# A fused attention and feed-forward kernel: score tiles in visits of three pairs instead of quarters of four, side jobs cut into pieces, and matmuls without a use in idle places

**Profiler page.** One profiled execution on the slowest core, in us unless ns is written; L12 is line 12 of the kernel. 1 busy time (PEld: TensorE's weight loads), 2 busy tenths in 40 slices (PEclk: granted clock), 3 DMA queues, 4 the chain that ended last, 5 costly groups with the idle time before them and its releaser, 6 DMA issues.

```text
span 438.7 us, 7222 instructions
## 1 busy us (share of the span) xinstructions
PE 419.6 (96%) x2511; PEld 175.9 (40%) x2511; DVE 350.8 (80%) x616; ACT 319.4 (73%) x625; POOL 124.0 (28%) x189
## 2 busy tenths in 40 slices
PE   7889999999999999999999999999999999999996
PEld 4436334333443343433443344333443334333343
DVE  2896478898989898888889897988889887889512
ACT  2303477788777887788778887888878877788782
POOL 6052242204350246005340246006340252000100
PEclk9855599999999999999999999999999999999999
DMA  6565143233622353143623453244614343221000
GB/s 170 179 184 146 51 145 110 58 104 129 206 73 70 109 205 116 56 128 132 221 58 88 128 176 104 62 124 132 224 54 116 132 162 87 76 62 31 26 26 25
DMA packets 40720, 49.21 MB, mean 112 GB/s; under 512 B 6654, under 2 KB 23327, under 8 KB 40676
## 3 DMA queue, kind: packets, MB, share of 16 engines
q1 hardware_dynamic: 40684, 48.75, 35.9%
HBM read 27.56 MB, written 20.71 MB: 110 GB/s over the span
## 4 chain that ended last, share of the span: by engine, by line
PE 79%; ACT 7%; DMA 6%; DVE 5%; SPq 2%; issue 1%; POOL 0%; DVEq 0%; POOLq 0%
PE ps_u L262 27%; PE ps_e L238 25%; PE ps_m L227 10%; ACT probs L461 5%; PE ps_side L196 5%; DVE negmax L532 3%; PE ps_side L210 3%; PE ps_e L246 2%; DMA k_scratch<-parts 2%; DMA q_stack<-max_rows 2%; PE ps_side L203 2%; DMA k_stack<-k_scratch 1%; PE ps_side L214 1%; PE ps_side L199 1%; ACT u_sb L423 1%
## 5 line engine op out<-in xcount | busy, mean ns | idle before, releaser
L532 DVE TENSOR_REDUCE negmax<-ps_m 128x1 f32<-128x512 f32 x512 | 325.1, 685 | 56.5 <-PE ps_m L227 55.0
L461 ACT ACTIVATE probs<-ps_e 128x512 f32<-128x512 f32 x512 | 274.6, 601 | 63.7 <-PE ps_e L238 60.7
L227 PE MATMUL ps_m<-k_stack,q_stack 33*128 33x512 f32 x512 | 195.3, 469 | 4.1 <-DVE negmax L532 2.1
L238 PE MATMUL ps_e<-q_stack,k_stack 35*128 35x512 f32 x512 | 189.2, 456 | 8.9 <-ACT probs L461 7.3
L262 PE MATMUL ps_u<-probs,v_ones 128*32 128x512 f32 x1024 | 138.9, 615 | 0.0
L238 PEld LDWEIGHTS ps_e<-q_stack,k_stack 35*128 35x128 f32 x512 | 79.8, 189 | 129.2 <-ACT probs L461 84.9
L227 PEld LDWEIGHTS ps_m<-k_stack,q_stack 33*128 33x128 f32 x512 | 80.6, 192 | 15.5 <-DVE negmax L532 9.8
L656 POOL TENSOR_TENSOR max_parts<-negmax,ones 128x16 fp32r<-128x16 f32 x32 | 7.1, 223 | 163.7 <-DVE negmax L532 163.7
L262 PEld LDWEIGHTS ps_u<-probs,v_ones 128*32 128x32 f32 x1024 | 20.3, 108 | 42.9 <-ACT probs L461 37.4
L646 POOL TENSOR_TENSOR parts<-qk_f,ones 128x512 fp32r<-128x512 f32 x14 | 14.6, 1040 | 63.4 <-ACT qk_f L423 63.4
L423 ACT ACTIVATE max_rows<-ps_e 32x128 f32<-32x128 f32 x32 | 8.5, 267 | 20.1 <-PE ps_e L246 20.1
(11 more groups left out here) (77 smaller groups left out, 221.4 us busy)
## 6 DMA issues: line engine op xcount, KB each, us to landing
q_stack<-q_scratch SPq DMA_DIRECT2D x62, 128.0 KB, 2.4
k_stack<-k_scratch SPq DMA_DIRECT2D x62, 128.0 KB, 2.6
q_scratch<-parts SPq DMA_DIRECT2D x14, 512.0 KB, 3.9
k_scratch<-parts SPq DMA_DIRECT2D x14, 512.0 KB, 3.8
w_sb<-in_w SPq DMA_DIRECT2D x8, 256.0 KB, 3.3
w2T<-in_w2t SPq DMA_DIRECT2D x8, 256.0 KB, 3.6
u_scratch<-u_sb SPq DMA_DIRECT2D x112, 18.0 KB
heads<-u_scratch SPq DMA_DIRECT2D x7, 256.0 KB, 3.3
```

The costliest lines, as they stand in the source:

```text
L227: nc.tensor.matmul(ps_m[:, tile % ROUND, :], rows(q_stack, group, i, M_ROWS)[:, c * P:(c + 1) * P], rows(k_stack, group, i, M_ROWS), start ...
L238: nc.tensor.matmul(ps_e[:, slot % ROUND, :], rows(k_stack, group, i, E_ROWS)[:, c * P:(c + 1) * P], rows(q_stack, group, i, E_ROWS), start ...
L461: nc.scalar.activation(probs[:, quarter % 2, i, :], ps_e[:, slot % ROUND, :], ACT.Exp, scale=float(HD) ** -0.5).then_inc(e_done, 1)
L532: nc.vector.tensor_reduce(negmax[:, group % 2, column:column + 1], ps_m[:, tile % ROUND, :], AX_X, ALU.max, negate=True).then_inc(m_done, 1)
```

**Starting point.**

| what | value |
|---|---|
| time, median of 2 executions | 459.64 us (452.9 and 466.39) |
| the profiled execution: its own time | 440.56 us |
| its span | 438.7 us |
| busy: TensorE matmul | 419.6 us, 96% |
| busy: VectorE | 350.8 us, 80% |
| busy: ScalarE | 319.4 us, 73% |
| mean granted TensorE clock | 0.957 of full speed |
| granted clock, 0 to 10 us / 20 to 56 us / from 60 us on | 1.00 / 0.50 / 1.00 |

**Computes.**

```python
xn = layernorm(x)
q, k, v = (split_heads(xn @ W) for W in (Wq, Wk, Wv))
v_r = einsum('bhnd,sd->bhns', v, rope)
scores = softmax(einsum('bhnd,bhmd->bhnm', q, k) / sqrt(8))
o = einsum('bhnm,bhms->bhns', scores, v_r)
o = einsum('bhnt,ts->bhns', o, rope)
attn = merge_heads(o) @ Wo + bo
h1 = einsum('gmh,goh->gmo', xn, W1) + b1
h2 = einsum('gmo,gho->gmh', h1, W2) + b2
out = x + attn + h2
```

**Modification.** The stream of pairs is cut into visits of three pairs (171 visits in place of 128 quarters). After a visit's pairs come, in this order, at most one PV product, at most one stretch of a side job (one or two pieces beside a PV, up to four without), and the transpose of a group's maxima. The M tiles run 26 tiles ahead instead of 28. Visits with none of the three get six bf16 matmuls of 256 columns whose result nobody reads, and the start gets 51 more of them between its M tiles. The folded weights of the first batch move from the start into the loop (job "w12a"). The exponentials get a third buffer. ScalarE, VectorE, GpSimd and the DMA queue follow the new order; in the queue, the stores of the first group's products, of the output and the load of the feed-forward weights change places with their neighbours.

```diff
-QUARTERS = B * NG * C
-PER_BATCH = NG * C
-LAG = 7
+TILES = B * H * C
+GROUP = GH * C
+PER_BATCH = H * C
 ROUND = 3
+LAG = 26
 WARM = 28
-def e_slot(quarter, i):
-    between = quarter % C >= 2 and quarter // C < B * NG - 1
-    return 1 + (GH * C + 1) * (quarter // C) + GH * (quarter % C) + i + between
+VISITS = -(-TILES // ROUND)
+def first_visit(b):
+    return -(-PER_BATCH * b // ROUND)
+def pv_visit(quarter):
+    return -(-GH * (quarter + 1) // ROUND)
+PV_AT = {pv_visit(quarter): quarter for quarter in range(TILES // GH)}
+def max_visit(group):
+    return (GROUP * (group + 1) - 1 - LAG) // ROUND + 1
+MAX_AT = {max_visit(group): group for group in range(1, B * NG)}
...
+UNTRANSPOSE_AT = [VISITS - 6, VISITS - 4, VISITS - 2]
+PIECES = {"xnT": 1, "q": 4, "k": 4, "v": 4, "w12a": 5, "w12": 5, "out": 4}
+AT_ONCE = {"xnT": (1, 1), "q": (2, 4), "k": (2, 4), "v": (1, 3), "w12a": (1, 3), "w12": (1, 3), "out": (1, 2)}
+OUT_VISIT = 12
+def jobs_of(b):
+    if b == B - 1:
+        return ["out"]
+    return ["xnT", "q", "k", "w12a", "v", "w12"] if b == 0 else ["xnT", "q", "k", "v", "w12", "out"]
...
+def side_plan():
+    plan = {}
+    for b in range(B):
+        v = first_visit(b)
+        for name in jobs_of(b):
+            if name == "out":
+                v = max(v, first_visit(b) + OUT_VISIT)
+            done = 0
+            while done < PIECES[name]:
+                upto = min(PIECES[name], done + AT_ONCE[name][v not in PV_AT])
+                plan[v] = (b, name, done, upto)
+                done, v = upto, v + 1
+        assert v <= first_visit(b + 1)
+    return plan
...
-START = ["xnT", "qd0", "kd0", "q", "k", "qd1", "kd1", "v", "gram", "b1T", "wo2", "w12"]
-START_EVACS = ["xnT", "q", "k", "v", "b1T", "wo2", "w12"]
+START = ["xnT", "qd0", "kd0", "q", "k", "qd1", "kd1", "v", "gram", "b1T", "wo2"]
+START_EVACS = ["xnT", "q", "k", "v", "b1T", "wo2"]
...
-        probs = sb("probs", [P, 2, GH, T], F32)
+        probs = sb("probs", [P, 3, GH, T], F32)
...
+            def keep_warm(bank, count):
+                for _ in range(count):
+                    nc.tensor.matmul(bank[:, 0:2 * P], ones[:, 0:P // 2].bitcast(BF16), ones[:, :].bitcast(BF16),
+                                     start=True, stop=True)
...
                 last.then_inc(pv_done, 1)
             def untranspose(g):
+            def side_pieces(b, name, p0, p1):
                 bank = ps_side[:, :]
+                if p0 == 0:
+                    begin(job(b, name))
+                if name == "xnT":
+                    pe.wait_ge(xn_ready, 4 * b + 8)
+                    last = transpose4(bank, lambda c: xn[:, c, :])
+                if name in ("q", "k"):
+                    last = project(bank, {"q": wq_sb, "k": wk_sb}[name][:, :], b + 1, p0 * P, p1 * P)
+                if name == "v":
+                    for c in range(p0, p1):
+                        last = values(bank, b + 1, c)
+                if name in ("w12a", "w12"):
+                    of = b if name == "w12a" else b + 1
+                    if p0 == 0:
+                        pe.wait_ge(ffn_in, 32 * of + 32)
+                    for c in range(p0, p1):
+                        if c < FC:
+                            w12_chunk(bank, c)
+                        else:
+                            last = bias_sum(bank, of)
+                if name == "out":
+                    if p0 == 0:
                         pe.wait_ge(norm_done, b)
+                    for c in range(p0, p1):
+                        cells = bank[:, c * D:(c + 1) * D]
+                        ffn_chunk(cells, b - 1, c)
+                        last = attention_chunk(cells, c)
+                if p1 == PIECES[name]:
+                    last.then_inc(side_mm, 1)
+            def visit(v):
+                for n in range(ROUND * v, min(TILES, ROUND * (v + 1))):
+                    e_tile(n)
+                    if n + LAG < TILES:
+                        m_tile(n + LAG)
+                if v in PV_AT:
+                    pv(PV_AT[v])
+                if v in SIDE_AT:
+                    side_pieces(*SIDE_AT[v])
+                elif v not in PV_AT and v not in MAX_AT:
+                    begin(jobs_before(v))
+                    keep_warm(ps_side, 6)
+                if v in MAX_AT:
+                    max_transpose(MAX_AT[v])
+                if v in UNTRANSPOSE_AT:
+                    untranspose(UNTRANSPOSE_AT.index(v))
-            def quarter_step(quarter):
-                b, e = quarter // PER_BATCH, quarter % PER_BATCH
-                mq = quarter + LAG
-                for i in range(GH):
-                    e_tile(quarter, i)
-                    if mq < QUARTERS:
-                        m_tile(mq, i)
-                    if i == 1:
-                        middle(b, e)
-                if quarter > 0:
-                    pv(quarter - 1)
-                if quarter % C == 1 and quarter // C + 1 < B * NG:
-                    max_transpose(quarter // C + 1)
...
+            keep_warm(ps_u, 4)
...
+            m_visit(1)
...
+            m_visit(2)
...
+            m_visit(3)
...
-            for i in range(GH):
-                m_tile(2, i)
-            pe.wait_ge(start_split, 2)
...
-            for i in range(GH):
-                m_tile(3, i)
-            for i in range(GH):
-                m_tile(4, i)
+            keep_warm(ps_u, 5)
+            m_visit(4)
+            keep_warm(ps_u, 9)
+            m_visit(5)
+            keep_warm(ps_u, 9)
+            m_visit(6)
+            keep_warm(ps_u, 6)
             pe.wait_ge(direct_done, 4)
-            pe.wait_ge(start_act, evacuated("b1T"))
             max_transpose(0)
-            for i in range(GH):
-                m_tile(5, i)
-            pe.wait_ge(ffn_in, 32)
-            pe.wait_ge(start_act, evacuated("v"))
-            for c in range(FC):
-                w12_chunk(at["w12"], c)
-            bias_sum(at["w12"], 0).then_inc(start_mm, 1)
-            for i in range(GH):
-                m_tile(6, i)
+            m_visit(7)
+            keep_warm(ps_u, 9)
+            m_visit(8)
+            keep_warm(ps_u, 9)
             pe.wait_ge(start_act, len(START_EVACS))
-            for quarter in range(QUARTERS):
-                quarter_step(quarter)
-            pv(QUARTERS - 1)
+            for v in range(VISITS):
+                visit(v)
+            pv(TILES // GH - 1)
...
```

More of the change, by code:

```diff
@@ new lines, in e_slot @@
+def e_slot(n):
+    return 1 + n + sum(ROUND * (v + 1) <= n for v in MAX_AT)
+def max_slot(group):
+    return 0 if group == 0 else e_slot(ROUND * (max_visit(group) + 1)) - 1
+E_SLOTS = [e_slot(n) for n in range(TILES)]
+UNTRANSPOSE_AT = [VISITS - 6, VISITS - 4, VISITS - 2]
[6 more added lines that the diff above has]
+    return ["xnT", "q", "k", "w12a", "v", "w12"] if b == 0 else ["xnT", "q", "k", "v", "w12", "out"]
@@ new lines, in job @@
+def job(b, name):
+    return 6 * b + jobs_of(b).index(name)
+def side_plan():
[12 more added lines that the diff above has]
+    return plan
@@ L70, in build, with jobs_before @@
+SIDE_AT = side_plan()
+def jobs_before(v):
+    return max([job(b, name) + 1 for u, (b, name, _, upto) in SIDE_AT.items() if u < v and upto == PIECES[name]],
+               default=0)
+START = ["xnT", "qd0", "kd0", "q", "k", "qd1", "kd1", "v", "gram", "b1T", "wo2"]
+START_EVACS = ["xnT", "q", "k", "v", "b1T", "wo2"]
 def build(nc, x, wq, wk, wv, wo, bo, w1, b1, w2t, b2, rope16, headmask, identity, wd, lomask, edge, out):
@@ L169, in max_column, with max_tile @@
             return GH * C // 2 * (i % 2) + C * (i // 2) + c
+        def max_tile(m):
+            t = m % GROUP
+            return m // GROUP, 2 * (t // 8) + (t % 2 ^ 1), t % 8 // 2
         start_bank = {"xnT": ps_side[:, :], "qd0": ps_e[:, 0, :], "kd0": ps_e[:, 1, :], "q": ps_side[:, :],
-                      "k": ps_u[:, :], "qd1": ps_e[:, 2, :], "kd1": ps_e[:, 0, :], "v": ps_side[:, :],
-                      "gram": ps_e[:, 1, :], "b1T": ps_e[:, 2, :], "wo2": ps_u[:, :], "w12": ps_side[:, :]}
+                      "k": ps_e[:, 2, :], "qd1": ps_e[:, 0, :], "kd1": ps_e[:, 1, :], "v": ps_side[:, :],
+                      "gram": ps_e[:, 2, :], "b1T": ps_side[:, :], "wo2": ps_e[:, 2, :]}
         last_cells = [ps_e[:, 0, 0:D], ps_e[:, 1, 0:D], ps_e[:, 2, 0:D], ps_side[:, 0:D]]
@@ L215, in attention_chunk, with m_tile, e_tile @@
                                         start=False, stop=True)
-            def m_tile(mq, j):
-                tile, group, i, c = GH * mq + j, mq // C, j ^ 1, mq % C
-                if mq % C == 0 and j == 0 and group > 0:
+            def keep_warm(bank, count):
+                for _ in range(count):
+                    nc.tensor.matmul(bank[:, 0:2 * P], ones[:, 0:P // 2].bitcast(BF16), ones[:, :].bitcast(BF16),
+                                     start=True, stop=True)
+            def m_tile(m):
+                group, i, c = max_tile(m)
+                if m % GROUP == 0 and group > 0:
```

(196 more changed lines are left out.)

8 lines of the change are left out of this document (1 added, 7 removed).

**Forecast.** The prediction took the loop to be bound by TensorE, VectorE close behind, with TensorE at the lower clock from 20 to 56 us. 440.6 - 12 - 8 = 420, put at 423 us for remaining low-clock time, between 406 and 446.

**Outcome.** Slower: a run takes 4.5% more time than it did.

The changed kernel takes 474.54 us (median of 11 executions, 460.39 to 487.08). The kernel before, measured again beside it, takes 448.60 us (median of 10, 439.41 to 470.14). The ratio is 1.045, with a 95% interval of 1.031 to 1.059: slower, where 423 us was forecast.

A forecast was written before the change was run, and what follows sets the result against it.

The forecast's parts named there:

- the clock term: Start of the loop: 9 to 10 us from the stretch at 37 to 57 us, perhaps 3 more earlier; about -12 us.
- strongest way to slower: In the loop: all 31 groups wait 1.5 us for maxima, VectorE runs dry, clock falls; about 475 us; slower given 0.04.
- The forecast that the loop gains 8 us: Pairs in the loop: four stretches of three replace six of two, 17 us less over 512 pairs; half kept, -8.
- VectorE's 1.95 us: Loop visits without side work: VectorE needs 1.95 us for a visit, so they fall to that floor and no further.
- The fear that the maxima would come late: In the loop: maxima have one to two and a half visits before their E tile; put inside the halved gain.
- Its reading that the maxima had left TensorE idle for 0.88 us before: Loop of the kernel before: two quarters between maxima and E tile already left TensorE 0.88 us idle once.

**Why the prediction was wrong.**

The main cause of the loss is one transfer. The change moved the first batch's folded weights into the loop and, with them, the load of the second batch's feed-forward weights, to 64 us. TensorE waited 4.2 us for it, the clock fell to 1.2 GHz during the wait, and it stayed there for 51 us; from 70 us on TensorE had no idle time in them. With that load alone issued earlier, the median fell from 471.3 to 446.5 us on the same chip; near the fastest executions it then took 1.012 of the kernel before (interval 1.001 to 1.024).

- **The forecast that 12 us come back from the clock** took only the start into account: it said that added matmuls would keep the clock up where it fell, for a stretch at 0.50 from 19 to 57 us. They didn't: in both traces of the changed kernel the clock fell at 18 to 19 us all the same. The stretch did end sooner there, at 39 us, but that isn't a gain to count on. Three traces with the early load and the same start ended it at 54, 50 and 49 us, one without the added matmuls at 49 us, and the kernel before with only the load moved, its start unchanged, at 46 us.
- **The step that failed** is the clock term, "the matmuls added to the start should keep the clock up where it fell at 20 us. Sum: about -12": it priced the clock as something that the change could only improve. In its place the low time grew, which cost some 23 us (below). The prediction named a fall of the clock only as part of its strongest way to slower, tied to waits for the maxima, and left the moved load out of the sum. That load stood in the change, with the wait for the first batch's job ahead of it. The test was to be had from the numbers of before: the load was now to be issued behind the stack's reload, which stood at 68 to 70 us there, and it would take 3.3 to 3.6 us to land; the first matmul that needs it stood at 66.9 us.
- **What time at the lower clock costs** can be read from the executions, each of which has a span and a mean granted clock; the time at the lower clock is 2 x span x (1 - mean clock). Over 20 executions of the kernel before, a straight line through span against time at the lower clock gives 425.3 us at none and 0.38 us for each us; over 18 of the changed kernel 427.1 and 0.42; over 10 with the early load 424.7 and 0.41. So at full clock the kernels would lie within 3 us of each other, an extrapolation, since no execution had less than 21 us at the lower clock; and none of them would reach the 423 us of the forecast. They differ in the median time at the lower clock: 49 us before, 107 us after, 50 us with the early load. 58 us more at about 0.4 are 23 us, most of the 27.5 us between the median spans of these executions before and after (444.3 and 471.8 us). That slower executions of the kernel before spend longer at the lower clock, as the prediction supposed, is borne out by its line. The Trainium skill, TensorE: Matmul & The Clock Gate, section Terms, puts the penalty at the low time times the part of the clock that is held back. By that, an estimate would be 0.5 for each us; the lines here give 0.38 to 0.42, and the measurement decides.
- **The forecast that the loop gains 8 us** failed too; a group of 16 pairs takes 12.23 us at full clock in both kernels. The saving from fewer changes of work is there, in the size forecast: three pairs take 0.91 us undisturbed, where two took 0.67. But the work is spread unevenly over the visits. After one with a PV the next stretch of pairs took 0.96 us, after one without a PV 1.40 us. The prediction said that short visits would fall to VectorE's 1.95 us and kept half of the gain for that; nothing was left. With VectorE reading half of each row, a group took 11.85 us, so VectorE's part is 0.39 us of the 0.9 us lost per group. The rest isn't shown by a run of its own. The trace of the changed kernel has four stretches in twelve groups that wait for the maxima; they are 3.1 us longer than four undisturbed ones, 0.26 us for a group. What is left, some 0.2 us, is likely ScalarE's, by the waits of the weight loads.
- **The fear that the maxima would come late** was right in kind and small in size: TensorE waited nine times for them, 4.5 us in all, against three times and 1.4 us before. The way to slower that the prediction named put 1.5 us on each of 31 groups. Its reading that the maxima had left TensorE idle for 0.88 us before was wrong: that was a weight load's idle time, at 214.90 us, and the PV of 1.06 us that began at 213.86 us ran until then.
- **The fillers**, the added matmuls whose result nobody reads, seem to help the clock, though not in the start. Without any of them, and with the load issued early, four executions all had 116 to 123 us at the lower clock and took 469 to 472 us; with them seven of ten had 77 us or less, and the others 101 to 138. Which of them matter, those in the start or those in the visits, wasn't separated.
- **What stays open:** of four traces with the early load (one with VectorE reading half rows, one without fillers), two show the clock falling at 65.6 and 67.5 us all the same, behind waits of 0.8 and 0.7 us; in the others it held there behind waits of 0.7 us. So a fall can follow a short gap, and nothing in the traces told which gap it would follow; other falls in the loop, in six of the eight traces, had no late load near them. That the late load matters rests on the executions: no execution of the changed kernel had less than 65 us at the lower clock, while six of ten with the early load had 51 us or less, and the kernel before went down to 21. With the late load put into the kernel before, the fall behind the hole came in the one trace taken, but two of four executions had only 51 and 56 us at the lower clock. So the load is shown to cost the changed kernel some 25 us at the median; that its gap alone lowers the clock each time isn't shown.

**What to carry to other kernels.**

When a change moves a job out of the start, follow the buffers that it reads: the load that overwrites them moves with it, and it must have landed before the first instruction that needs it. A gap in TensorE's work is to be priced with the clock that it may lose, and not with its own length: here one gap of 4 us was followed by 51 us at the lower clock, at about 0.4 some 20 us. Equal counts of pairs helped this kernel only where the rest of the visit was as long as what the engines behind it needed; the visits without a PV gave back what the others saved.

**What the hardware showed that I had not expected.**

After the hole the clock stayed at 0.50 while TensorE was busy for 47.00 of 47 us. In five traces a low stretch began between 65 and 68 us, three times in a hole and twice behind a short wait; it lasted 51 to 65 us, in the old loop and in the new. Falls elsewhere in the loop and the tail, without a long gap, lasted 7 to 38 us in the variants of the changed kernel, and once 82 us in the kernel before with the late load. The Trainium skill, TensorE: Matmul & The Clock Gate, section HAM oscillation — how this bites in real kernels, says that a wait for a DMA can lower the clock so that the work behind it starts slow. The traces agree, with waits of 4.2, 3.1 and 7.4 us, in each of which the clock fell. Reading half of a row, 256 columns instead of 512, took VectorE 419 ns in place of 683, so by a line through these two points, an estimate, 155 ns of a reduction don't depend on its length.
